# The first batch's sends to the experts: from among the last attention masks to behind them

**Profile.** One profiled execution on the slowest core, in us unless ns is written; L12 is line 12 of the kernel. 1 busy time (PEld: TensorE's weight loads), 2 busy tenths in 40 slices (PEclk: granted clock), 3 DMA queues, 4 the chain that ended last, 5 costly groups with the idle time before them and its releaser, 6 DMA issues.

```text
span 1048.0 us, 18020 instructions
## 1 busy us (share of the span) xinstructions
PE 881.6 (84%) x5997; PEld 437.4 (42%) x5997; DVE 708.7 (68%) x1480; ACT 558.5 (53%) x659; POOL 437.1 (42%) x829
## 2 busy tenths in 40 slices
PE   6699999999999877599947988999999988768771
PEld 4222233222223544389943533333333332258771
DVE  6779999999999767544426796778777844035145
ACT  3488898889889531222214304555555565444331
POOL 5154552453353600178871402333333333725761
PEclk9599999999999999799986578999999998889886
DMA  5961001101200402047744423211320110447873
GB/s 174 219 150 47 21 26 45 35 10 45 67 19 1 140 14 73 8 119 185 193 50 131 142 93 93 73 54 60 93 78 16 46 48 2 153 114 226 282 259 93
DMA packets 74751, 96.84 MB, mean 92 GB/s; under 512 B 9706, under 2 KB 55626, under 8 KB 71210
## 3 DMA queue, kind: packets, MB, share of 16 engines
q1 hardware_dynamic: 65696, 84.90, 27.3%
q0 software_dynamic: 8128, 9.59, 4.4%
q10 hardware_dynamic: 864, 1.57, 0.4%
HBM read 74.96 MB, written 24.22 MB: 95 GB/s over the span
## 4 chain that ended last, share of the span: by engine, by line
PE 47%; DVE 24%; issue 10%; POOL 9%; ACT 4%; DMA 4%; SPq 1%; DVEq 0%; ACTq 0%; POOLq 0%
PE acc_ps L873 10%; DVE mx L569 6%; PE acc_ps L1215 6%; PE tail_ps L1161 5%; DVE R L1748 4%; POOL moe_rows L2414 4%; PE causal_ps L1198 4%; POOL sent_rows L2488 3%; DVE tails L1754 3%; PE causal_ps L835 3%; PE causal_ps L1362 2%; PE causal_ps L846 2%; POOL G L2405 2%; ACT EX L1596 1%; PE tail_ps L835 1%
## 5 line engine op out<-in xcount | busy, mean ns | idle before, releaser
L1596 ACT ACTIVATE EX<-causal_ps 128x1024 f32<-128x1024 f32 (+1 forms) x160 | 147.0, 939 | 155.5 <-PE causal_ps L1198 154.5
L569 DVE TENSOR_REDUCE mx<-tail_ps 128x1 f32<-128x512 f32 x266 | 157.6, 634 | 39.7 <-PE tail_ps L1164 21.7
L1455 ACT ACTIVATE R<-R 128x2048 f32<-128x2048 f32 (+1 forms) x80 | 134.7, 1737 | 0.5 <-DVE R L1748 0.5
L2465 POOL TENSOR_TENSOR pacer<-eps_ln 128x1 f32<-128x1 f32 x160 | 32.1, 201 | 209.1 <-ACT EX L1596 208.3
L1198 PE MATMUL causal_ps<-QE,KE 75*128 75x512 bf16 (+3 forms) x384 | 103.6, 342 | 7.8 <-DVE mx L569 3.1
L1161 PE MATMUL tail_ps<-KM,QM 72*128 72x512 bf16 (+1 forms) x320 | 102.5, 347 | 8.8 <-DVE mx L569 3.0
L1748 DVE TENSOR_SCALAR R<-causal_ps 128x1024 f32<-128x1024 f32 (+1 forms) x88 | 94.0, 1070 | 15.3 <-PE causal_ps L835 14.2
L1462 ACT ACTIVATE R<-R 128x1792 f32<-128x1792 f32 (+4 forms) x80 | 100.5, 1268 | 0.0
L1754 DVE TENSOR_REDUCE tails<-causal_ps 128x1 f32<-128x768 f32 (+4 forms) x96 | 92.9, 968 | 10.6 <-PE causal_ps L846 9.8
L1215 PE MATMUL acc_ps<-EX,VS 128*32 128x512 f32 (+3 forms) x768 | 87.1, 529 | 3.0 <-POOL EX L2468 2.9
L2325 POOL TENSOR_TENSOR R<-R 128x512 f32<-128x512 f32 (+2 forms) x64 | 87.4, 1382 | 1.3
(11 more groups left out here) (332 smaller groups left out, 1680.1 us busy)
## 6 DMA issues: line engine op xcount, KB each, us to landing
ring<-e_pack SPq DMA_DIRECT2D x46, 384.0 KB, 4.0
QS<-q_parts SPq DMA_DIRECT2D x8, 576.0 KB
KS<-k_parts SPq DMA_DIRECT2D x24, 192.0 KB
QM<-q_parts SPq DMA_DIRECT2D x8, 576.0 KB
KM<-k_parts SPq DMA_DIRECT2D x24, 192.0 KB
QE<-q_parts SPq DMA_DIRECT2D x8, 576.0 KB
KE<-k_parts SPq DMA_DIRECT2D x24, 192.0 KB
wg<-in_wg_t SPq DMA_DIRECT2D x16, 256.0 KB, 3.0
```

The costliest lines, as they stand in the source:

```text
L569: return reduce(mx[:, par, hh, o0:o0 + step * (cnt - 1) + 1:step], scores[:, 0:cnt * w].rearrange("p (c w) -> p c w", w=w), AX.X, op, **how)
L1455: act.activation(R4[:, rp, h0:h0 + 2, 0:width], R1[:, rp, h0:h0 + 2, 0:width], ACT.Square).then_inc(squared, 1)
L1596: act.activation(EX[:, rp, hh, 0:width], causal_ps[hh % 2][:, 0:width], ACT.Exp, scale=float(D) ** -0.5).then_inc(exp_done, 1)
```

**Timings so far.**

- median of 3 runs: 1048.37 us (1047.64 to 1049.79)
- profiled execution, its own time: 1049.71 us
- its span: 1048.0 us
- granted TensorE clock, mean share of full: 0.907
- busy: PE / DVE / ACT / POOL: 84% / 68% / 53% / 42%
- chain that ended last, by engine: PE 47%, DVE 24%, issue 10%, POOL 9%, ACT 4%, DMA 4%
- of it POOL's sends, `sent_rows` L2488: 3%

**Task.**

```python
# layer 0: attention of a fourth power, then an expert-choice FFN (left out here)
scores = jnp.einsum('bqhd,bkhd->bhqk', Q, K) / math.sqrt(D_K)      # layer 1, 16 heads of 8
scores = jnp.where(causal, scores, -jnp.inf)
attn = jax.nn.softmax(scores, axis=-1)
out = jnp.einsum('bhqk,bkhd->bqhd', attn, V).reshape(Bx, Sx, N_HEADS * D_K)
x = _layernorm(x + out @ W_o)
...
gates = jax.nn.softmax(x @ Wg, axis=-1)                            # 8 experts, each token takes 2
top_g, top_i = jax.lax.top_k(gates, K)
top_g = top_g / top_g.sum(axis=-1, keepdims=True)
gate_h = jax.nn.silu(jnp.einsum('td,edf->etf', x, W1))
up = jnp.einsum('td,edf->etf', x, W3)
y = jnp.einsum('etf,efd->etd', gate_h * up, W2)
out = jnp.einsum('te,etd->td', w, y)                               # w holds the two shares of a token
x = _layernorm(x + out)
```

**Modification.** All 16 sends of batch 0 stand behind the last quad's masks, and the two waits for the routing (`f_placed`) and for the cleared rows (`packed`) move there with them. Nothing else of the program is changed.

```diff
-            def send_beside(s, hh):
-
-                if s in (2, 3):
-                    k = HQ * (s - 2) + hh
-                    if k == 0:
-                        pool.wait_ge(f_placed, 1)
-                        pool.wait_ge(packed, 16 * (B + 2 + F1 // P))
-                    send(0, k)
-
-            hide_later(NQ - 1, 1, take=False, after=send_beside)
-            for k in range(2 * HQ, TOP * KT):
+            hide_later(NQ - 1, 1, take=False)
+            pool.wait_ge(f_placed, 1)
+            pool.wait_ge(packed, 16 * (B + 2 + F1 // P))
+            for k in range(TOP * KT):
                 send(0, k)
             for t in range(6):
                 give_back(0, t)
```

**Outcome.** The kernel now needs 0.61% more time.

The changed kernel takes 1053.36 us (median of 15 runs, 1051.79 to 1062.33), the kernel before 1048.37 us (median of 15). The ratio is 1.0061, 95% interval 1.0043 to 1.0079, so it is slower, by well under 1%. The medians alone lie 5.0 us (0.48%) apart; three runs of the changed kernel at 1061 to 1062 us, whose granted clock was 0.89, lift the ratio above that, and no trace shows them. The profiled execution has a span of 1051.5 us, against 1048.0.

What follows compares the result with a forecast made beforehand. The prediction took POOL's serial list of sends as the bound: the last issue moves from 918.52 to about 925.3 us, and 1048.37 + 6.8 gives about 1055.2 us. It predicted 1055.1 us, range 1053.0 to 1057.2.

Steps and rivals of the forecast that it cites:

- what bounds: Where the change acts, POOL's serial list of sends was taken as the limit; delaying the last send should delay both batches.
- the cost of a send: On POOL, sends back to back stand 1.27 us apart; fifteen steps from 906.3 put the last issue at about 925.3.
- nothing behind absorbs it: Behind the sends, deviations wait for first tiles on ACT, second-batch sends come later on POOL; the 6.8 us stay whole.
- Its rival: Second batch's norm and routing hang on the attention's end; 2.5 us carry through, giving 1045.9 us; faster had chance 0.04.
- what the attention gives back: In the last quad, PE's 2.52 us wait for masks goes; last exponential near 905.6, first send near 906.3.
- 2.5 us of about 9.5 come back: On POOL, idle time between masks that held eight sends is lost, about 9.5 us; 2.5 us of it return.
- the number: Whole kernel: 1055.1 us forecast, range 1053.0 to 1057.2, with chance 0.91 of being slower.

**Why the prediction was right, and which term was off.**

**The main cause.** The changed kernel is slower (1053.36 against 1048.37 us, ratio 1.0061) because POOL issues the last of the first batch's 16 sends 4.3 us later. The eight sends that used to run while POOL masked the last quad now come behind it, and the sends were issued 1.27 us apart: the row of sends behind the masks lasts 10.2 us longer (19.06 against 8.87 us from its first issue to its last), of which the quicker attention gave 5.9 us back. Delaying the sends further by 2.17 us, with six dummy masks on POOL ahead of them, moved the second batch's last send by 2.18 us; with four sends left among the masks of the quad's step 3 the last issue was only 1.75 us later than before, and the kernel took 1051.32 us.

**Right: what bounds.** The prediction took POOL's row of sends as the limit. In the kernel before, POOL went from mask to send to mask from 892.9 to 909.5 us with no idle time but the issue gaps, and the chain of waits ran through the sends before and after the change. One such round in POOL's timeline of the kernel before:
```profile
...
900.41 0.21 POOL L2465 TENSOR_TENSOR pacer<-eps_ln 128x1 f32<-128x1 f32 x1
900.55 0.55 POOL L2468 TENSOR_SCALAR_AFFINE_SELECT EX<-EX 128x128 f32<-128x128 f32 x2
901.27 0.98 POOL L2488 DMA_INDIRECT sent_rows<-sent,pos  x1 [0.18 <-issue]
...
```

**Right: the cost of a send.** The prediction counted 1.27 us from start to start, as in POOL's timeline of the kernel before, although a send's record is only 0.96 us long; the changed kernel's 16 sends go from 904.11 to 923.17 us, 15 steps of 1.27 on average. The Trainium skill, in Perfetto Trace Analysis, section GPSIMD Engine Instruction, advises to time GpSimd's instructions by the spacing of their starts and not by their reported length; the trace agrees, with 1.27 against 0.96 us.

**Right: nothing behind absorbs it.** The prediction said that the deviations of the second batch's layer norm, and so that batch's routing, hang on the first expert tiles through ACT's program order. Its rival was that the second batch hangs on the attention's end, and the kernel gets faster, 1045.9 us. From a common mark ahead of the change the first batch's last send came 4.32 us later and the second batch's last send 4.35 us. The attention's earlier end went into an idle time of PE of 16.6 us, where 6.5 us had been. The slow start of the first tiles was no extra cost: from PE's first transpose to the deviations it took 6.04 us before and 6.08 after, with the granted clock at 0.50 at the start in both.

**Off: what the attention gives back.** The prediction took away PE's wait of 2.52 us for step 2's masks, moved the end of the quad forward by 2.5 us, and so put the first send near 906.3 us, 3.35 us before the first send of the row behind the masks in the kernel before (909.65), and the last at 925.3, 6.8 us later. (Its remark that 2.5 us of about 9.5 come back is not this sum, in which 3.35 us of 10.2 do.) The quad's last exponential came 5.15 us sooner and that first send 5.87 us sooner, both from the common mark, so the last send was 4.3 us later. The failed step is the term for the attention: it moved the rows behind the wait forward, but kept their lengths. Those lengths were of the half clock (0.50 of full, 1.2 GHz, from 899.3 to 903 us), to which the granted clock had fallen around the wait. Without the wait the clock stays at 1.00 (2.4 GHz), and the sums and scores behind it, 1.08, 1.03 and 1.94 us in a kernel with that wait, take 0.64, 0.61 and 1.06 us.

Putting four of the sends back among step 2's masks alone showed both parts at once: step 2's sums 2.35 us later, which the prediction had, and 2.60 us more in the five groups behind them, which it lacked and which is about what its first send was too late by (5.87 less 3.35, 2.5 us). A wait of 1.51 us made by dummy work, before any send was issued, slowed the next groups in the same way by 1.58 us; so it does not take the sends' traffic. Not every wait did it: one of 1.87 us a step later left the clock at 1.00. The Trainium skill, in TensorE: Matmul & The Clock Gate, section What's actually happening, says that the throttled state is the default and that activity lifts it, with two levels, half and full; the trace agrees, with 0.50 in the changed kernel from 917 to 928 us, where PE stood idle, and 1.00 from 893 to 903, where it worked.

In the kernel before, POOL's timeline shows no time that this half clock cost: POOL was busy without a break, so masks and sends set the pace. It was worth 2.6 us where the sends had left the masks of step 3: with four sends among step 2's masks only, POOL waited up to 2.15 us for an exponential there, so PE and ACT had become the limit.

**In part luck: the number.** With the attention's term put right the prediction's own sum is 1048.37 + 4.3, about 1052.7 us, just below its range of 1053.0 to 1057.2. The median of 1053.36 us lies inside by 0.4 us, because it moved 0.7 us more than the last send did.

**What the times can't settle.** No run shows where these 0.7 us come from. From the second batch's last issue to the end the profiled executions of the six kernels took 74.8 to 78.3 us; between the kernel before and the changed one this stretch went the other way, from 76.3 to 75.1 us. In five of the six the chain passes there through the landing of expert tiles' results, given back to memory (2.5 to 4.6 us), and in all six through a load behind it (4.6 to 5.4 us); which of them makes the differences was not examined.

**What to carry to other kernels.**

Work placed in an engine's idle gaps can pay even where it holds up the task around it, and it has its whole price in a row behind that task: here eight sends among the masks held the start of the row behind the masks up by 5.9 us and made that row 10.2 us shorter. When a change takes away a wait of PE, look at the granted clock behind the wait before moving the rows forward, since their lengths may be those of the half clock. And if only some of such sends can be hidden, it matters where: against all 16 behind the masks, four sends in the later step brought the last issue 2.6 us forward, the same four one step earlier 0.3 us. In the later step less of PE's work was left behind its wait, and the clock stayed at 1.00; which of the two counted for more was not separated.

**What the runs showed of the hardware.**

The length of PE's wait alone did not tell whether its clock falls. Behind a wait of 1.51 us that ended at 898.0 us the granted clock was 0.69 from 899.3 to 903 us; behind one of 2.52 us that ended at 899.3 it was 0.50 in that stretch; but behind one of 1.87 us that ended at 902.9, a step later in the quad, it was 1.00 from 903 to 906 us. What else decides it these runs do not show.

Chained masks of 128x128 on POOL, each waiting for the one before, cost 0.36 us each here (six held the first send up by 2.18 us), while two masks in a row that do not wait for each other have a joint record of 0.54 us.
